# A decoder layer's cross-attention: new instruction orders on TensorE, ScalarE and VectorE, and one store moved in the DMA queue

## The diff under test

TensorE's list has the input's transposes `x` ahead of the first two scores instead of behind them, and only two scores (the third and fourth) between these and `q`, where it had three. VectorE takes `k` before the first two maxima, `peak` last, and `newton` before `ta`. ScalarE takes `p2q` right behind `q`. SyncE issues the load of `xin` and the first part of k before the store of `x_out`. No operation is added or removed.

```diff
-CROSS_PE = """s s x s x2t s e e s q e s e wo e s s e pv v e e pv pv nm pv k"""
-CROSS_ACT = """k x p2k x2t e e q e e p2q e e e e ln nm xo"""
-CROSS_DVE = """tb s s k s norm s t2 peak s q s y s s bn v ta newton"""
+CROSS_PE = """x s s x2t s e e s q e s s e wo s e s e v e pv e pv pv nm k pv"""
+CROSS_ACT = """k x p2k x2t e e q p2q e e e e e e ln nm xo"""
+CROSS_DVE = """tb k s s norm s s t2 q s s y s s bn v newton ta peak"""
 CROSS_POOL = """p3k p3q neg resid"""
...
                     sp.dma_start(cT[a.slot][:], cT_in[a.n]).then_inc(c_loaded[a.slot], 16)
-                if last is not None:
-                    o = last
-                    lone_wait(sp, ready, n_const, (xo_ready, o.count(2, 2)))
-                    sp.dma_start(x_out[o.n].rearrange("(p t) e -> p t e", t=qt), xo[o.slot][:]).then_inc(x_stored[o.slot], 16)
-                if ahead is not None:
                     lone_wait(sp, ready, n_const, (x_done, a.count(1, -2)), (resid_ready, a.count(1, -2)))
                     sp.dma_start(xin[a.slot][:], x_in[a.n].rearrange("(p t) e -> p t e", t=qt)).then_inc(x_loaded[a.slot], 16)
                 if new is not None:
                     b = new
                     lone_wait(sp, ready, n_const, (p1_ready, b.count(2, 1)), (st_done, b.count(units, -2 * units)))
                     place(b, 1, 0)
+                if last is not None:
+                    o = last
+                    lone_wait(sp, ready, n_const, (xo_ready, o.count(2, 2)))
+                    sp.dma_start(x_out[o.n].rearrange("(p t) e -> p t e", t=qt), xo[o.slot][:]).then_inc(x_stored[o.slot], 16)
+                if new is not None:
+                    b = new
                     lone_wait(sp, ready, n_const, (p2_ready, b.count(2, 1)))
                     place(b, 1, 1)
```

## The program it belongs to

```python
x = layernorm(x + self_attention(x))            # 256 keys, block mask
x = layernorm(x + cross_attention(x, ctx))      # 120 keys, one 16x16 weight per head for q, k, v
x = layernorm(x + ffn(x))                       # 256 -> 1024 -> 256, 16-bit rounding of the activations

def cross_attention(query, ctx):
    q = einsum('bshd,hed->bshe', query, wq) + bq
    k = einsum('bthd,hed->bthe', ctx, wk) + bk
    v = einsum('bthd,hed->bthe', ctx, wv) + bv
    attn = softmax(einsum('bshd,bthd->bhst', q, k) / 4)
    return einsum('bhst,bthd->bshd', attn, v).reshape(b, s, 256) @ wo.T + bo
```

## Baseline

| | |
|---|---|
| time, median of 3 runs | 3242.18 us (3239.34 to 3243.98) |
| the profiled execution's own time | 3237.61 us |
| its span | 3235.9 us |
| TensorE (PE) busy over the span | 2841.8 us (88%) |
| VectorE (DVE) busy | 2464.0 us (76%) |
| ScalarE (ACT) busy | 1715.5 us (53%) |
| GpSimd (POOL) busy | 1334.3 us (41%) |
| DMA, mean over the span | 64.5% of 16 engines, 137 GB/s |
| mean granted TensorE clock | 0.938 of full speed |

### Its profile

How to read it: one execution, slowest core, us unless ns; L and a number is a source line. 1 busy time by engine, 2 the same in 40 slices (tenths; PEclk the granted TensorE clock), 3 DMA queues, 4 the chain that set the end, 5 groups by cost and what they waited for, 6 DMA issues and landing times. The chain is left out here.

```text
span 3235.9 us, 77354 instructions
## 1 busy us (share of the span) xinstructions
PE 2841.8 (88%) x21714; PEld 2031.5 (63%) x21714; DVE 2464.0 (76%) x5422; ACT 1715.5 (53%) x3331; POOL 1334.3 (41%) x2306
## 2 busy tenths in 40 slices
PE   4999999999999999985888888888886599899998
PEld 3666666666666666654666666666664244688887
DVE  3778887877787787764788888888786788677776
ACT  2445554545554455443566666666564488444444
POOL 4666666666666666652222222222221244111111
PEclk8999999999999999996888888888887799999999
DMA  6666667766766776635667767776674488555554
GB/s 87 111 114 110 110 111 115 108 110 111 113 111 111 113 110 111 111 61 110 130 132 136 140 135 134 135 142 132 129 137 107 151 304 304 208 195 186 186 186 149
DMA packets 377425, 444.53 MB, mean 137 GB/s; under 512 B 87440, under 2 KB 303632, under 8 KB 377360
## 3 DMA queue, kind: packets, MB, share of 16 engines
q1 hardware_dynamic: 377360, 443.73, 64.5%
HBM read 146.81 MB, written 117.44 MB: 82 GB/s over the span
## 5 line engine op out<-in xcount | busy, mean ns | idle before, releaser
L458 ACT ACTIVATE probs<-bank 128x512 f32<-128x512 f32 (+2 forms) x896 | 488.2, 569 | 413.2 <-PE bank L376 408.1
L503 DVE TENSOR_REDUCE negmax<-bank 128x2 f32<-128x512 f32 (+2 forms) x896 | 553.0, 644 | 154.8 <-PE bank L354 152.5
L1428 PE MATMUL bank_f<-w2q,hq 128*128 128x256 f32 x2048 | 443.7, 380 | 6.8 <-ACT hq L1443 6.8
L1428 PEld LDWEIGHTS bank_f<-w2q,hq 128*128 128x128 f32 x2048 | 390.1, 191 | 60.4 <-ACT hq L1443 7.1
L984 DVE TENSOR_REDUCE negmax<-bank 128x4 f32<-128x480 f32 x512 | 320.2, 647 | 120.7 <-PE bank L800 120.5
L350 PE MATMUL bank<-mask,ident_b 128*128 128x512 bf16 (+2 forms) x896 | 331.5, 370 | 78.5 <-DMA kst<-part2k 53.9
L302 POOL TENSOR_SCALAR_AFFINE_SELECT probs<-probs 124x438 f32<-124x438 f32 (+1 forms) x640 | 347.3, 543 | 78.5
L800 PE MATMUL bank<-kst,qst 96*128 96x120 bf16 x2048 | 213.2, 249 | 149.9 <-DMA qst<-part2q 143.9
L354 PE MATMUL bank<-kst,qst 96*128 96x256 bf16 (+1 forms) x2048 | 332.3, 253 | 0.0
L930 ACT ACTIVATE probs<-bank 120x512 f32<-120x512 f32 x512 | 283.0, 597 | 84.2 <-PE bank L811 83.5
L376 PE MATMUL bank<-qst,kst 99*128 99x256 bf16 (+1 forms) x2048 | 317.0, 254 | 3.8 <-DMA qst<-nmT 3.1
(11 more groups left out here) (170 smaller groups left out, 5438.0 us busy)
## 6 DMA issues: line engine op xcount, KB each, us to landing
hidden_scratch<-hid SPq DMA_DIRECT2D x96, 512.0 KB, 2.7
back<-hidden_scratch SPq DMA_DIRECT2D x96, 512.0 KB, 5.2
x_scratch<-xo SPq DMA_DIRECT2D x128, 256.0 KB, 2.6
qst<-part0q SPq DMA_DIRECT2D x192, 130.0 KB, 3.9
kst<-part0k SPq DMA_DIRECT2D x192, 130.0 KB, 4.4
qst<-part0q SPq DMA_DIRECT2D x192, 128.0 KB, 3.8
xT<-in_xT SPq DMA_DIRECT2D x64, 260.0 KB, 2.8
qst<-part1q SPq DMA_DIRECT2D x128, 130.0 KB, 4.4
```

What stands on the lines that cost most here:

```text
L458: nc.scalar.activation(probs[u][:], e_bank[i % 2][:, 0:nh * cols], ACT.Exp, scale=float(dh) ** -0.5).then_inc(probs_ready, 1)
L503: nc.vector.tensor_reduce(negmax[:, t, h0:h0 + nh], s_bank[i % 2][:, 0:nh * cols].rearrange("p (h k) -> p h k", k=cols), AX.X, ALU.max, ne ...
L1428: last = nc.tensor.matmul(banks[2 + c.parity][:, t * d:(t + 1) * d], hq[j % 2][:, i, t * P:(t + 1) * P], w2q[:, 2 * j + i, :], start=(j + ...
```

## Forecast, written ahead of the run

The prediction took a step-to-step loop, with no engine full, to bound the cross-attention: 15.5 us a step, 13.7 after; 1.7 us over some 62 steps gives 105 us, so 3137 us, in 8 of 10 cases 3085 to 3195.

## Measured

Faster: a run takes 3.4% less time than it did.

The changed kernel takes 3129.43 us (median of 4 runs, 3124.80 to 3133.39), the kernel before in the same comparison 3240.76 us: a ratio of 0.9659, 95% interval 0.9636 to 0.9681, or 111 us less. The profiled execution has a span of 3130.6 us.

The account below looks back on a forecast made before the run.

Parts of the forecast that it names:

- A loop from step to step over the last q part bounds the kernel before: Cross-attention: no engine full; first scores wait 2.2 us a step for the previous step's last q part; step 15.5 us.
- x and restk both leave the loop: Cross-attention: input transposes and restk both fit into the wait ahead of the first scores, so x2t can follow two scores.
- q starts about 2.6 us after the scores, restq ends 1.5 us earlier, the q parts leave 1.3 to 1.8 us earlier: Cross-attention step: q start was 4.28 us after the scores; the 5.26 us from last issue to scores stays.
- VectorE is next in line; 13.7 us a step, not 12.6: Cross-attention: VectorE busy 12.6 of 15.5 us; with tb, restk, peak ahead of the maxima, 13.7 expected; 1.7 us saved a step.
- The granted clock may rise a little: TensorE: granted clock, 0.88 on average, may rise a little with a shorter wait; no time given.
- The strongest way to slower: an engine stands at a word that comes late: VectorE at restk or TensorE at k: half a microsecond more a step, about 3273 us; slower by over 0.2%: 0.06.
- The store's place in the DMA queue: SyncE's order of the x_out store and the loads: the prediction gave it no time.

## Looking back

### Why the prediction was right in time and partly wrong in its reasons

The main cause of the 111 us: restk, the VectorE instruction that reads k's projection out of the shared bank, was moved ahead of the step's first maxima. The transposes x2t and behind them the projection of q wait for that bank, so q now starts 2.53 us after the first scores where it took 4.54, the q parts for the next step leave earlier, and VectorE no longer stands waiting for scores: its idle time fell from 2.77 to 0.79 us a step and the step from 15.34 to 13.59 us. With only restk and the transposes x moved in the old lists the kernel took 3167.9 us, 66 us less than the kernel before beside it. The rest of the gain came with the other words. In the new lists x2t and q also stand behind one score fewer, and both places are needed there: with restk's place put back alone the kernel took 3266.1 us, with x2t and q put back alone 3311.4 us, both slower than the 3237 us that the kernel before took beside them. Part of all this is TensorE's clock, which rose with the shorter wait. What newton ahead of ta, peak at the end and p2q behind q are worth each was not measured.

- *A loop from step to step over the last q part bounds the kernel before.* Right. With q started earlier in that loop VectorE's wait for the first scores, 77.3 us in 700, went to 0.6, and the way from the last issue of a q part to the next scores stayed (5.26 and 5.29 us), as forecast.
- *x and restk both leave the loop.* Right for restk, wrong for x. With the transposes put back behind the first scores the kernel took 3134.5 us, 5 us more than one beside it with them ahead. They had not been the last to come: x2t waits for restk, in both kernels (18.5 us in 700 before, 16.9 after), and the transposes are through by then. The first word of the new TensorE list is worth almost nothing; this step put a price on both together without asking which of the two ends later.
- *q starts about 2.6 us after the scores, restq ends 1.5 us earlier, the q parts leave 1.3 to 1.8 us earlier.* Right: 2.30 us (2.53 on average), 1.71 us and 1.54 us in the step shown. But the forecast put it all down to the order, and a part is the faster clock: x2t's four matmuls took 0.72 us on average where they had taken 1.10.
- *VectorE is next in line; 13.7 us a step, not 12.6.* The number was right (13.59), the reason only half, and with some luck: 12.6 is VectorE's work, which measured 12.80, and for the 1.1 us on top no working was given. (The forecast's 15.5 less 13.7 is 1.8 us, not 1.7; measured were 1.75.) VectorE is busy 94% of the stretch, but with 0.53 us of its work per step taken out the time stayed, 3126.4 us: it then waited for part0k, the first part of k on ScalarE, which comes after ScalarE's xo, the normed output of another batch, which comes after VectorE's own newton and shift. No single engine ends the step: in the step looked at, VectorE's work, this detour over ScalarE and the loop over the q parts lie within a few tenths of a microsecond of each other. The Trainium skill, on the page "Perfetto Trace Analysis", section "Identifying the Most-Contended Engine", says to optimise the engine with the highest occupancy first; here that engine was VectorE, and its work cut by half a microsecond a step bought nothing that can be measured.
- *The granted clock may rise a little.* Mis-sized: it rose from 0.89 to 0.98. What that is worth alone was measured on the kernel before, with the k projection computed three times over to fill TensorE's wait: clock 0.96, and 36 us less, about a third of the gain. There q started 3.94 us after the first scores, so 0.60 of the 2.01 us can come from the clock alone and the rest needs the orders; the clock's share in the changed kernel itself was not separated. In the prediction the clock carried no part of the sum, which came out all the same: that the 1.7 us taken for the orders alone matched orders and clock together is luck.
- *The strongest way to slower: an engine stands at a word that comes late.* It did not happen in the change, but it was close by: with q and x2t back behind one more score TensorE waited 106.2 us in 700 for maxima, VectorE 87.3 us for part0q, and the kernel was 75 us slower than before the change.
- *The store's place in the DMA queue* was given no price, rightly: with the old place and the new lists the kernel took 3129.7 us.

### What to carry to other kernels

When several engines work through fixed lists, ask of each wait not only what ended it but which of the inputs came last; moving the other input ahead was worth 5 us here. Read the lists against each other after every move: two words moved in the old lists took 66 us off, but with one place of the new lists put back two kernels were slower than the one before the change. An engine that is 94% busy need not be the bound; a chain that leaves it and comes back was as long as its work here, and taking work away showed it.

### What the hardware showed that was not expected

A tiny VectorE instruction got more than twice as long by its place. `newton`, 128 x 2 elements, takes 393 ns in the kernel before and 868 ns after (medians of 1600 to 2300 us). Timeline of before and of after, with the GpSimd sum beside it:

```profile
2008.69 1.27 POOL L764 TENSOR_TENSOR xb<-xin,b_o 128x512 f32<-128x512 f32 x1
...
2009.58 0.39 DVE L1037 TENSOR_TENSOR newton<-var,rstd 128x2 f32<-128x2 f32 x1
```

```profile
2005.23 1.27 POOL L766 TENSOR_TENSOR xb<-xin,b_o 128x512 f32<-128x512 f32 x1
...
2005.67 0.85 DVE L1039 TENSOR_TENSOR newton<-var,rstd 128x2 f32<-128x2 f32 x1
```

In both it ends with GpSimd's sum, at 2009.97 and 2009.96 us before, at 2006.52 and 2006.50 us after. It does so in every step from 1600 to 2300 us of both kernels, at most 0.03 us behind the sum: it is held until GpSimd is through, and the profile books that as its duration, not as a wait. The Trainium skill says on the page "SBUF — State Buffer", section "Summary: rules for kernel authors", that of a VectorE instruction with two SBUF inputs and a GpSimd instruction that reads SBUF the second one to issue is fully blocked until the first finishes; this trace agrees, with 0.85 us for newton beside a sum that ends 0.02 us earlier. The instruction got 868 - 393 = 475 ns longer, because it now comes earlier in the sum, and this lies on the detour newton, shift, xo, part0k; moving GpSimd's sum away was not tried.

The second is what TensorE's wait does to the clock. Windows of the kernel before: the wait, and the stretches behind it.

```profile
2010.30:2012.50 2.20, 0.00 (x0) 0.00 (x0) 0.88 (x3) 1.58 (x4) 0.00 (x0) 1.00 0.99 203
2012.50:2014.00 1.50, 1.45 (x12) 1.46 (x13) 0.84 (x2) 0.00 (x0) 0.00 (x0) 0.50 0.81 232
2014.00:2016.00 2.00, 1.84 (x13) 1.47 (x12) 1.97 (x6) 0.90 (x2) 0.60 (x1) 0.52 0.65 189
2016.00:2018.00 2.00, 2.00 (x20) 1.76 (x18) 2.00 (x5) 1.63 (x4) 0.04 (x1) 1.00 0.30 70
```

TensorE did nothing for 2.2 us, and then ran at 0.50, the 1.2 GHz level, for some 3.5 us, just where the first scores and x2t of the loop lie; from about 2016 us, and so for q in this step, it ran at 1.00, 2.4 GHz. A mean clock of 0.89 hides that the slow part falls on the path that counts: filling the wait with useless matmuls made the kernel 36 us faster.
